# A transformer layer on eight cores: another order of the work between the attention and the second MLP matrix

### What is the reference?

```python
# B=2, L=2048, D=512, 16 heads of 32, FF=2048, float32
ssg = silu(c) @ ada_w + ada_b                 # six vectors of D per sequence
msa_shift, msa_scale, msa_gate, mlp_shift, mlp_scale, mlp_gate = split(ssg, 6)
h = layernorm(x, ln1) * (1 + msa_scale) + msa_shift
q, k, v = split(h @ qkv_w + qkv_b, 3)
a = softmax(q @ k.T / sqrt(32)) @ v           # per head
x = x + msa_gate * (a @ proj_w + proj_b)
h = layernorm(x, ln2) * (1 + mlp_scale) + mlp_shift
h = gelu_tanh(h @ fc1_w + fc1_b)
x = x + mlp_gate * (h @ fc2_w + fc2_b)
```

### What was edited?

Three things are moved, and nothing is added or left out. The copy of the last denominators goes from ScalarE to VectorE. VectorE does the residual of the next tile ahead of the scaling of the current one, and TensorE's transposes of a tile stand behind more of the projections (those of tile 3 behind the first early fc1 slice). The gating of the second MLP weight's quarters stands behind slices 3, 7 and 11 where it stood behind 1, 5 and 9, its rounding behind the gelu of slices 4, 8 and 12 (before 2, 6 and 10), and its lower part ahead of slices 4, 8 and 12 on VectorE (before behind 3, 7 and 11); the gating of fc2's bias stands behind slice 9, before behind 11.

```diff
 # TensorE
             proj(1, 1)
-            proj(2, 0)
             proj(1, 2)
             proj_last(1)
+            proj(2, 0)
             proj(2, 1)
+            proj(2, 2)
+            proj_last(2)
             proj(3, 0)
             turn_m(0)
-            proj(2, 2)
-            proj_last(2)
             proj(3, 1)
-            turn_m(1)
             proj(3, 2)
             proj_last(3)
+            turn_m(1)
             turn_m(2)
-            turn_m(3)
             for f in range(EARLY):
                 early_fc1(f)
+                if f == 0:
+                    turn_m(3)
 # ScalarE
             copy_outputs(LAST)
-            copy_denominators(LAST)
...
+                if f in (4, 8, 12):
+                    upper2(f // 4)
                 if f in (4, 8):
                     upper1(f // 4 + 1)
-                if f % 4 == 2 and f < 12:
-                    upper2(f // 4 + 1)
 # VectorE
+            dve.wait_ge(sums_done, all_summed(LAST))
+            dve.wait_ge(norm_done, LAST)
+            nc.vector.tensor_copy(rec[:, :], den_ps[:, :]).then_inc(den_copied, 1)
             dve.wait_ge(den_turned, 1)
...
             residual(0)
+            residual(1)
             normalise_m(0)
-            residual(1)
+            residual(2)
             normalise_m(1)
-            residual(2)
             normalise_m(2)
+            residual(3)
             split_m(0)
-            residual(3)
+            split_m(1)
             normalise_m(3)
-            split_m(1)
             split_m(2)
             gate_w2(0)
             split_m(3)
...
             for f in range(FT):
+                if f in (4, 8, 12):
+                    lower2(f // 4)
                 dve.wait_ge(g32_done, f + 1)
...
-                if f < 12 and f % 4 == 1:
+                if f < 12 and f % 4 == 3:
                     gate_w2(f // 4 + 1)
                 if f in (4, 8):
                     lower1(f // 4 + 1)
-                if f % 4 == 3 and f < 12:
-                    lower2(f // 4 + 1)
-                if f == 11:
+                if f == 9:
                     gate_b2()
```

### What does the profiler show before the change?

The page is one execution under the profiler, slowest core; times in us unless marked ns, Lnnn a source line. Parts: engine busy times, 40 slices in busy tenths (PEclk is TensorE's granted clock), DMA queues, the critical chain, the costliest instruction groups (busy, mean ns, idle before and its releaser), DMA issues.

```text
span 489.5 us, 6767 instructions; the slowest of 8 cores (488.1 to 489.5 us)
## 1 busy us (share of the span) xinstructions
PE 474.3 (97%) x2534; PEld 308.8 (63%) x2534; DVE 311.5 (64%) x532; ACT 217.0 (44%) x387; POOL 160.5 (33%) x140
## 2 busy tenths in 40 slices
PE   8899999999999999999999999999999888999997
PEld 8677887787787545444544444543443687888885
DVE  4655568588667977667665866835950784645433
ACT  2444223223211656647655655667783475141210
POOL 1100000000000487667667568768790100000000
PEclk9899999999999999999999999999999979999999
DMA  7947798965044932333063200008103970000002
GB/s 190 306 174 217 220 286 219 288 196 146 23 150 87 189 72 66 65 68 65 2 148 69 65 2 16 9 1 273 31 1 119 239 265 1 0 0 1 0 2 86
DMA packets 26744, 53.31 MB, mean 109 GB/s; under 512 B 3336, under 2 KB 3400, under 8 KB 26712
## 3 DMA queue, kind: packets, MB, share of 16 engines
q1 hardware_dynamic: 26712, 52.88, 39.2%
HBM read 40.93 MB, written 11.03 MB: 106 GB/s over the span
## 4 chain that ended last, share of the span: by engine, by line
PE 85%; DVE 6%; DMA 3%; issue 3%; ACT 2%; POOL 0%; SPq 0%; POOLq 0%; ACTq 0%
PE bank L632 19%; PE bank L743 12%; PE bank L590 12%; PE bank L734 11%; PE bank L887 9%; PE bank L873 8%; PE bank L753 5%; DVE mpart L1144 3%; DMA x_in<-in_x 2%; PE bank L554 2%; PE bank L763 2%; ACT prob L1013 2%; PE bank L573 1%; PE bank L693 1%; PE bank L565 1%
## 5 line engine op out<-in xcount | busy, mean ns | idle before, releaser
L1144 DVE TENSOR_REDUCE mpart<-bank 128x1 f32<-128x512 f32 x256 | 160.6, 682 | 63.4 <-PE bank L590 63.0
L359 POOL TENSOR_TENSOR pair<-prob 128x512 f32<-128x512 f32 x112 | 148.3, 1353 | 99.0 <-ACT prob L1013 98.8
L1013 ACT ACTIVATE prob<-bank 128x512 f32<-128x512 f32 x256 | 132.6, 616 | 76.6 <-PE bank L734 75.5
L590 PE MATMUL bank<-ks,qs 96*128 96x512 f32 x256 | 107.7, 428 | 1.8 <-DVE mpart L1144 0.9
L734 PE MATMUL bank<-qs,ks 97*128 97x512 f32 x256 | 92.3, 408 | 1.6 <-ACT prob L1013 1.1
L590 PEld LDWEIGHTS bank<-ks,qs 96*128 96x128 f32 x256 | 47.7, 188 | 48.4 <-issue 21.1
L743 PE MATMUL bank<-prob,vs 128*32 128x512 f32 x512 | 62.2, 598 | 0.0
L734 PEld LDWEIGHTS bank<-qs,ks 97*128 97x128 f32 x256 | 47.6, 189 | 23.0 <-ACT prob L1013 13.5
L534 POOL TENSOR_TENSOR rstd<-var_eps,minus_half 128x1 f32<-128x1 f32 x20 | 11.5, 573 | 133.0 <-DVE var_eps L1093 133.0
L989 ACT ACTIVATE st<-bank,qkv_b 128x512 fp32r<-128x512 f32 x20 | 13.6, 688 | 44.8 <-PE bank L632 42.8
L743 PEld LDWEIGHTS bank<-prob,vs 128*32 128x32 f32 x512 | 13.8, 109 | 29.3 <-issue 16.5
(11 more groups left out here) (139 smaller groups left out, 649.0 us busy)
## 6 DMA issues: line engine op xcount, KB each, us to landing
ks<-k_dram SPq DMA_DIRECT2D x45, 256.0 KB, 6.3
w_raw<-in_fc_w SPq DMA_DIRECT2D x8, 1024.0 KB, 13.8
k_dram<-st SPq DMA_DIRECT2D x15, 512.0 KB, 5.4
ada<-in_ada_w SPq DMA_DIRECT2D x6, 1024.0 KB, 13.6
x_in<-in_x SPq DMA_DIRECT2D x8, 512.0 KB, 12.3
qs<-q_dram SPq DMA_DIRECT2D x12, 256.0 KB, 8.2
q_dram<-st SPq DMA_DIRECT2D x4, 512.0 KB, 6.9
wk_raw<-in_qkv_w SPq DMA_DIRECT2D x2, 512.0 KB, 12.4
```

The costliest lines, as they stand in the source:

```text
L359: engine.tensor_tensor(pair[pair_slot(s, p)][:, j, :], prob[2 * p % RING][:, j, :], prob[(2 * p + 1) % RING][:, j, :], ALU.add).then_inc(p ...
L590: nc.tensor.matmul(mx_ps[n % NBANK][:, :], qs[s % 3][0:STACK, j, q * P:(q + 1) * P], ks[s % 2][0:STACK, j, c * CH:(c + 1) * CH], start=Tru ...
L1013: nc.scalar.activation(prob[kt % RING][:, j, :], score_bank(HG * n + j)[:, :], ACT.Exp, scale=SCALE).then_inc(exp_done, 1)
L1144: nc.vector.tensor_reduce(mpart[:, jq, c:c + 1], mx_ps[n % NBANK][:, :], AX_X, ALU.max).then_inc(mx_free, 1)
```

### How long did it take before?

| | |
|---|---|
| median of 3 runs | 491.24 us (490.7 to 491.25) |
| profiled execution: time / span of the slowest core | 491.27 us / 489.5 us |
| spans of the 8 cores | 488.1 to 489.5 us |
| mean granted TensorE clock | 0.99, 0.993, 0.99, 0.99, 0.99, 0.997, 0.99, 0.993 |
| busy: TensorE, its weight loads, VectorE, ScalarE, GpSimd | 97%, 63%, 64%, 44%, 33% |
| chain that ended last | TensorE 85%, VectorE 6%, DMA 3%, issue 3%, ScalarE 2% |

### Did it help?

Change in run time: -0.85%.

The changed kernel takes 486.98 us (median of 4, 486.8 to 487.6), the kernel before 491.25 us: ratio 0.9915, 95% interval 0.9903 to 0.9927. That is 0.85% less, clear of the noise. Ratios, and the medians quoted for experiments, leave out executions in which the cores of a die ran at a lower clock throughout; beside two experiments only two of seven executions of the kernel before remain, and these two have no ratio.

What follows compares the result with a forecast made beforehand. Bound by TensorE's waits between output copy and fc2, on VectorE's serial chain and a gelu; fc2 starts at 409.2 us, not 412.5 us: 3.3 us, rounded to 3.5 us for the clock, giving 487.7 us, range 485.7 to 489.6 us.

Steps and rivals of the forecast that it cites:

- the start of fc1: Front, ahead of the early fc1 slices: fc1 starts near 392.3 us, not 394.7 us, 2.4 us sooner.
- A tile costs about 1.9 us, not 3.0 us: VectorE's chain at the front: the next residual fills the 0.66 us wait for each rstd, shortening each tile's step.
- The inverse 0.5 us sooner: Front: the denominator copy moves from ScalarE to an idle VectorE, so the inverse comes about 0.5 us sooner.
- the forecast's list of three: TensorE's waits ahead of fc2: 0.77 and 2.95 us for normalised tiles, 1.3 us for a gelu.
- Both are off that path: Ahead of fc2: 2.28 us gating and 1.92 us rounding no longer delay gelu 3, which ends near 407.4 us.
- the 1.3 us of idle is closed: TensorE's wait for a gelu ahead of fc2 goes, less some 0.4 us; fc1 slice 4 ends near 409.2 us.
- I count no gain: Clock at 0.50 from 394.0 to 399.3 us: a 2.3 us gap should still bring this; otherwise up to 2 us more.
- The way to slower: Lower clock starts earlier, covering remaining projections and early fc1; a late quarter stalls a pair: 492.5 us; slower 0.04.

### Why was the prediction right?

The forecast was 487.7 us in a range of 485.7 to 489.6 us, faster with a chance of 0.87; measured were 486.98 us, 4.3 us less than before. The direction and the mechanism held. Two terms were sized too small: the clock's and, by a little, the start of fc1. Marks below are counted from a core's first projection, as cores start it up to 2.3 us apart; the forecast's marks are put on the same count.

- **The main cause.** Two chains meet where the second MLP matrix (fc2) begins: TensorE's own work on projections and fc1, and the gelus, held back by VectorE and ScalarE preparing the second weight. The change shortens both at once. With the weight's steps moved alone, the last gelu that fc2 needs came 2.9 us sooner, but fc2 only 1.3 us, as TensorE's own work stood there; the kernel took 489.66 us, 1.6 us less; with the front alone (denominator copy, order of residuals, transposes), 491.62 us, nothing won; with both, 486.98 us, 4.3 us less. The forecast had this in its sum (both chains done by 409.2 us, the start of fc2), but not that the front would be worth nothing alone and the weight's steps 1.6 us.
- **"A tile costs about 1.9 us, not 3.0 us": low.** The step from one residual (a tile's projected attention added to x) to the next was 3.01 us with the old order on VectorE. With the new one it was 2.06, 2.72 and 3.25 us; without waits a step is 1.90 us, and 2.35 us with a scaling in it. The last residual came where forecast all the same (13.13 us, forecast 13.2 us), though behind a scaling and not held by projections. The old order put back alone cost 2.9 us of time and started fc1 2.03 us later: 1.6 us by the last residual, and 0.4 us because the second tile's lower part then stands behind the fourth tile's scaling. The scaling of the second tile itself did not come sooner (done at 12.2 us, 11.8 us before). The forecast had fc1 2.4 us sooner; it was 2.64 us. What holds it now are TensorE's last projections, behind which the second tile's transposes stand.
- **"The inverse 0.5 us sooner".** 0.53 us: with the copy back on ScalarE, fc1 and fc2 both moved by that. TensorE had waited for this copy, 0.32 us before the change, a wait that the forecast's list of three lacks. VectorE took 0.69 us for this copy of 128x512 from PSUM, and 0.43 us for one that also writes 128x512, within SBUF. The Trainium skill ("VectorE: DVE Perf Modes", section "Why PSUM operands drop a tier") states that a PSUM operand keeps float32 from the faster copy mode; the two durations agree. ScalarE took 0.59 us for the same copy, so the gain is not a faster engine but the place: the copy ran ahead of ScalarE's output copy, not behind it. ScalarE itself was idle for 3.35 us ahead of the output copy; whether the same place there would have served was not run.
- **"Both are off that path", "the 1.3 us of idle is closed".** Gelu 3, the last that fc2 needs, ended at 31.0 us (forecast 31.9), fc1 slice 4 at 32.86 us (forecast 33.7), and no wait stood ahead of fc2. Later quarters cost no wait at all: TensorE had none behind the start of fc2, and took 76.8 to 76.9 us from there to the end, 76.9 to 77.1 before.
- **"I count no gain" for the clock: the step that was mis-sized.** The clock fell again, as forecast, behind an idle of 2.63 us (forecast 2.3), but on six cores of eight, and for 3.3 us where it had been at 0.50 for 5.3 us with work in it. Between the starts of fc1 and fc2, 12 matmuls of 256 columns ran at the lower clock on the slowest core after, 20 before: at 0.213 against 0.120 us each, 0.75 us, where the forecast had rounded 0.2 us in. That is most of what is missing from the sum on the cores that end last: 33.7 us from the first projection to fc2 forecast, 32.86 us measured. On two cores it did not fall here, and they reached fc2 at 31.32 us: 1.5 us sooner, where the forecast had put up to 2 us.
- **Order or clock?** The two can be told apart by cores with nearly the same count of slow matmuls: 36.05 us to fc2 on a core with 10 before, 32.87 us on one with 11 after. 3.2 us come from the order; between the slowest cores (36.98 and 32.86 us) about 0.9 us more come from the clock. Ten extra matmuls in the 2.63 us of idle ahead of fc1 kept the clock at 1.00 on all cores and took the kernel to 485.45 us: 1.5 us is what the lower clock still costs after the change.
- **The way to slower** (the lower clock and a stalled pair) did not come. What cost time with the front alone was another: gating and rounding held gelu 3, TensorE waited 2.0 to 3.0 us ahead of fc2, and on five cores a second stretch of 3.3 us at 0.51 followed. That kernel took 491.62 us, 1.0012 times the kernel before. Nine extra matmuls in that wait took the second stretch away and the time to 489.97 us.

Why the clock fell on six of eight cores behind the same idle of 2.63 us, and not on the other two, is open.

### What carries over to other kernels?

Where two chains meet, read the end of both before pricing a move on one: the gain is the distance to the other chain, and the same edit can be worth nothing alone and 2.7 us once the other chain is short (front alone 491.62 us, later gating alone 489.66 us, both 486.98 us). Put work that has slack of many microseconds (a weight's later quarters) behind the last step that the meeting point needs, and fill a wait for another engine's small result with the next tile's first step. A wait of 2 to 3 us on TensorE may cost another 1.5 us through the clock; count matmuls at the lower clock on all cores before and after.

### What did the runs show of the hardware?

- The granted clock fell behind TensorE waits of only 2.0 us (front alone, core 4) and 2.63 us, and not always: of eight cores with the wait of 2.63 us the clock stayed at 1.00 on two (changed kernel, and the front alone) and on three (copy back on ScalarE). Behind the waits ahead of fc2 with the front alone, the clock fell on a core with 2.00 us and not on cores with 2.69, 2.76 and 3.03 us; on another core with 3.03 us it fell. The length of the wait alone does not tell. The fall can also come up to 1.5 us after work has resumed, as at 394.2 us behind a wait that ended at 392.66 us.
- The two levels seen are 1.00 and 0.50, that is 2.4 and 1.2 GHz. The Trainium skill ("TensorE: Matmul & The Clock Gate", section "What's actually happening") describes the lower level as the resting state that activity lifts; both kernels with extra matmuls in a wait agree, as work with unused results removed the low stretches.
- TensorE work whose results nobody uses made a kernel faster twice: 491.62 to 489.97 us, and 486.98 to 485.45 us.
